# A decoder block on one core: the attention stage's 66 turns written out in place of a loop

## The chip, the cores and the metric

The kernel is one program on one core of a Trainium2 chip. TensorE (PE, with its weight loads as PEld) multiplies matrices, VectorE (DVE), ScalarE (ACT) and GpSimd (POOL) work on elements, and SyncE (SP) issues DMAs. Each engine has a sequencer that runs the engine's own instruction stream, register and wait instructions among it; engines meet by semaphores alone. The metric is the device time of one execution in microseconds (us). Before the change: median 1242.04 us of 3 runs, 1241.2 to 1245.37.

## The reference, cut to what matters

x has 8 batch rows (B = 8) of 128 tokens by 512 features, fp32. Four layers are added to it one after the other: `x = x + L0(x)`, a linear layer with quantised weights; `x = x + L1(x)`, a linear layer with a low-rank adapter by row; `x = x + L2(x)`, attention; `x = x + L3(x)`, a linear layer plus a product with a mask of signs. The attention is what the change touches:

```python
q, k, v = x @ Wq.T, x @ Wk.T, x @ Wv.T       # 32 query heads, 8 key and value heads, of 128
q, k = rope(rmsnorm(q, wq)), rope(rmsnorm(k, wk))
keys, values = cache pages (16 pages x 32 tokens per row) + the 128 new ones
scores = where(valid, q @ keys.T / sqrt(128), -1e30)   # 4 query heads share a key head
out = softmax(scores) @ values @ Wo.T
```

## The kernel before

All four layers are one program. fp32 products are made of three passes: each operand is split into a rounded high part (names with H) and a rest (names with L), and `passes` (line 58) issues high x high, low x high and high x low; all their matmuls carry line 63.

**The attention stage** (`attention`, from line 120) works in turns n = -1 to 65. A turn is one key head (G = 8) of one batch row (B = 8), 64 in all (STEPS), with n = head * 8 + row. Each turn is a software pipeline of four parts at once, chosen by flags: `begins` prepares turn m = n + 1 (projects q, k, v; norm, rotation; transposes; splits), `works` makes the scores and the softmax of turn n, `ends` multiplies the probabilities of turn n - 1 with the values, `outs` projects turn n - 2's result and adds it to `acc`.

**TensorE's order in a full turn** is: scores of head 0 (`score(0)`, line 575; weight load and matmul at line 63, and the wait code at lines 583 to 587), probabilities' transposes (line 604), key and value projection, output projection and the scores of heads 1 to 3 between each other, query projection, then `times_values(0)` to `(4)` (probabilities x values of turn n - 1, 5 blocks of keys; p_o<-MH,vH in the rows) with transposes between, `turn_new_keys` (line 670, scores<-ident,k_rot) ahead of `times_values(3)`, `turn_queries` (line 679, turned<-ident,q_u) ahead of `times_values(4)`, and at last four transposes of the probabilities of turn n (line 604).

**VectorE** does for each head h of 4 `masked_max(h)`: a masked maximum over 640 scores (line 491, reads PSUM and `late`), and then `bias(h)` at line 497, a 128x1 instruction on row_max and q_inv, both in SBUF. `inverse(h)` (line 502) is the reciprocal of a head's sum. Between them lie the low parts: ML of each block of probabilities (line 471), the rotation of q (lines 540 to 544), kL, qL in two pieces (128 and 384 columns, line 471), q_sums (line 561), xL.

**ScalarE** makes exp(h) for each head (line 386), which waits for bias(h), the high parts MH (line 379), kv (406), the sum of squares of k (k_w, 409), kH (440, 442), qH (444), wH (418), xH (369).

**GpSimd** makes in each turn, in this order: vH and vL (lines 285 to 308), k_mean, the rotation of k (318 to 324), k_rot (327), `normalise(0)`, `normalise(1)` (line 294, prob x den_inv, 128x640), the low part of a chunk of weights wL (line 336), `normalise(2)`, q_u (341), `normalise(3)`, q_mean and q_inv (347, 349).

**SyncE** copies in each turn 16 cache pages of turn n + 3 into a buffer in HBM (`copy_pages`, line 90; page numbers are loaded from SBUF), loads k_raw and v_raw of turn n + 2 (lines 243, 245) and a chunk of weights (line 252).

**The order of the work** is written by hand: each engine runs its own function `turn(n, p, outs, ends, works, begins)`. `steps` (line 217) writes out turns -1, 0 and 1, then a hardware loop (`Fori`, line 222) over two turns each for n = 2 to 61, then turns 62 to 65. SyncE has its own loop over RING = 4 turns (line 266). In the loop n is a register expression: waits compare with registers, addresses that depend on n (`bass.ds`) are computed, and on VectorE, ScalarE and GpSimd a wait that has to hold up an engine instruction goes through `hold` (line 205):

```python
if isinstance(value, int):
    wait(engine, semaphore, value)
    return
engine.wait_ge(semaphore, value)     # line 211
engine.sem_inc(passed, 1)            # line 212
```

That is, with a constant it is a plain wait, which is attached to the next instruction; with a register it is a wait instruction of its own that also counts up a semaphore nobody reads.

Stages before (first two layers, lines 950 on) and after (`last_layer`, line 751) are not touched.

Of the kernel before, what the change touches and what calls it, by code (L numbers as in the profile page):

```python
# [18 lines left out]
R = 4  # L19
# [7 lines left out]
STEPS = G * B  # L27
# [90 lines left out]
def attention(nc, acc, xTs, qA, qB, kA, kB, ident, key_no, late_from, pages, wH, wL, wr, wall, kv_cache,  # L118
# [8 lines left out]
    with ctx:  # L127
# [72 lines left out]
        act_passed, pool_passed, dve_passed = sem("act_passed"), sem("pool_passed"), sem("dve_passed")  # L200
# [33 lines left out]
        @block.sync  # L234
        def _(sp):
            copy_pages = page_copier(nc, sp, pages, kv_cache, gathered, pages_copied)

            def load_pages(m, p, slot, times):

                wait(sp, cache_lo, m - 1)  # L240
                wait(sp, v_lo, m - 1)
                sp.wait_ge(pages_copied[slot], 16 * NPAGE * times)
                sp.dma_start(k_raw[p][:, :].rearrange("d (j s) -> d j s", j=NPAGE),
                             gathered[slot, 0, :].rearrange("(j d s) -> d j s", j=NPAGE, d=P)).then_inc(kv_in[p], 16)
                sp.dma_start(v_raw[p][:, :, :],
                             gathered[slot, 1, :].rearrange("(t k d) -> k t d", t=KT, k=P)).then_inc(kv_in[p], 16)
# [24 lines left out]
            for b in range(2):  # L271
                sp.wait_ge(x_lo, STEPS - B // 2 * (1 - b))
                load_mask(sp, mask, mask_rows(xTs), mask_in, b)
            for p in range(2):
                sp.wait_ge(kv_in[p], 32 * STEPS // 2)

        @block.gpsimd
        def _(pool):
# [8 lines left out]
            def turn(n, p, outs, ends, works, begins):  # L287
# [3 lines left out]
                def normalise(h):  # L291

                    hold(pool, pool_passed, inv_ok, n * R + h + 1)
                    done = Gp.tensor_scalar(prob[p][:, h, :], prob[p][:, h, :], den_inv[p][:, h:h + 1], 1.0,  # L294
                                            ALU.mult, ALU.mult)
                    if h == R - 1:
                        done.then_inc(normed, 1)

                if works:

                    if outs:
                        hold(pool, pool_passed, pv_done, (n - 1) * JT)
                    hold(pool, pool_passed, kv_in[p], 32 * (n // 2 + 1))
                    rounded(vH[p][:, KT, :], kv[p][:, 1, :]).then_inc(v_hi, 1)
                    rounded(vH[p][:, 0:KT, :], v_raw[p][:, :, :]).then_inc(v_hi, 1)
                    hold(pool, pool_passed, v_hi, (n + 1) * 2)
                    Gp.tensor_tensor(vL[p][:, KT, :], kv[p][:, 1, :], vH[p][:, KT, :].bitcast(FP32), ALU.subtract)
                    Gp.tensor_tensor(vL[p][:, 0:KT, :], v_raw[p][:, :, :], vH[p][:, 0:KT, :].bitcast(FP32),
                                     ALU.subtract).then_inc(v_lo, 1)
                if begins:  # L310
# [4 lines left out]
                    hold(pool, pool_passed, k_sq, m + 1)  # L315
                    Gp.tensor_scalar(k_mean[:, :], k_sum[:, :], 1.0 / P, EPS, ALU.mult, ALU.add).then_inc(k_mean_ok, 1)
                    hold(pool, pool_passed, k_turned, m)
# [3 lines left out]
                    hold(pool, pool_passed, k_mean_ok, m + 1)  # L321
                    Gp.tensor_tensor(k_inv[:, :], k_mean[:, :], halves[:, 0:1], ALU.pow).then_inc(k_inv_ok, 1)
                    hold(pool, pool_passed, k_parts, (m + 1) * 3)
                    Gp.tensor_tensor(k_u[:, :], k_u[:, :], k_w[:, :], ALU.add).then_inc(k_added, 1)
                    hold(pool, pool_passed, k_added, m + 1)
                    hold(pool, pool_passed, k_inv_ok, m + 1)
                    Gp.tensor_scalar(k_rot[:, :], k_u[:, :], k_inv[:, 0:1], 1.0, ALU.mult, ALU.mult
                                     ).then_inc(k_ready, 1)
                if works:
                    normalise(0)  # L330
                    normalise(1)

                    if not isinstance(n, int) or n < STEPS - 2:
                        at = bass.ds(((n + LEAD) % (2 * CHUNKS)) * CHUNK, CHUNK)
                        hold(pool, pool_passed, w_hi, n + 1)
                        Gp.tensor_tensor(wL[:, at], wr[:, :], wH[:, at].bitcast(FP32), ALU.subtract).then_inc(w_lo, 1)
                    normalise(2)
                if begins:

                    hold(pool, pool_passed, q_parts, m + 1)  # L340
                    Gp.tensor_tensor(q_u[:, :, :], q_u[:, :, :], q_w[:, :, :], ALU.add).then_inc(q_ready, 1)  # L341
                if works:
                    normalise(3)
                if begins:

                    hold(pool, pool_passed, sums_ok, m + 1)
                    Gp.tensor_scalar(q_mean[:, :], q_sums[:, :], 1.0, P * EPS, ALU.mult, ALU.add).then_inc(q_mean_ok, 1)  # L347
                    hold(pool, pool_passed, q_mean_ok, m + 1)
                    Gp.tensor_tensor(q_inv[q][:, :], q_mean[:, :], halves[:, :], ALU.pow).then_inc(q_inv_ok, 1)

            steps(pool, turn)

        @block.scalar
        def _(act):
# [10 lines left out]
            def place_row(m, parity):  # L365


                hold(act, act_passed, q_done, m - 1)
                A.copy(xH[parity][:, :, :], xTs[:, :, bass.ds((m % B) * P, P)]).then_inc(x_hi, 1)

            def turn(n, p, outs, ends, works, begins):
# [18 lines left out]
                if begins and (not isinstance(m, int) or m + 1 < STEPS):  # L390
                    place_row(m + 1, p)
                if is_turn(n, 0):
                    x2_block(1)
                if works:
                    soft(0)
                if is_turn(n, 1):
                    copy_row(4)
# [12 lines left out]
                if is_turn(n, 1):  # L410
                    copy_row(5)
                if works:
                    soft(1)
                    if not isinstance(n, int) or n < STEPS - 2:

                        at = bass.ds(((n + LEAD) % (2 * CHUNKS)) * CHUNK, CHUNK)
                        hold(act, act_passed, w_in, 16 * (n + 1))
                        A.copy(wH[:, at], wr[:, :]).then_inc(w_hi, 1)
                if is_turn(n, 0):
                    x2_block(2)  # L420
                if is_turn(n, 1):
# [3 lines left out]
                if is_turn(n, 1):  # L425
# [5 lines left out]
                if is_turn(n, 0):  # L431
# [4 lines left out]
                if begins:  # L436

                    hold(act, act_passed, kv_in[q], 32 * (m // 2 + 1))
# [9 lines left out]
                if is_turn(n, -1):  # L448
# [14 lines left out]
            steps(act, turn)  # L463

        @block.vector
        def _(dve):
# [11 lines left out]
            def turn(n, p, outs, ends, works, begins):  # L478
# [8 lines left out]
                def masked_max(h):  # L487

                    s = scores[h % 2][:, :, 0:HALF]
                    hold(dve, dve_passed, scored, n * R + h + 1)  # L490
# [3 lines left out]
                    if h == 0:  # L494
                        hold(dve, dve_passed, q_inv_ok, n + 1)
# [8 lines left out]
                if works:  # L504
                    hold(dve, dve_passed, late_ok, n + 1)
                    masked_max(0)
                if begins and (not isinstance(m, int) or m + 1 < STEPS):
                    low_row(m + 1, p)
                if is_turn(n, -1):
# [56 lines left out]
                if is_turn(n, 1):  # L566
# [4 lines left out]
            steps(dve, turn)  # L571

        @block.tensor
        def _(pe):
            def turn(n, p, outs, ends, works, begins):
# [3 lines left out]
                def score(h):  # L579
# [6 lines left out]
                    if not (isinstance(n, int) and n == 0 and h < 2):  # L586
# [95 lines left out]
                if is_turn(n, -1):  # L682
                    for b in range(4):
                        turn_row(b)
                if is_turn(n, 0):
# [3 lines left out]
                if is_turn(n, 1):  # L689
# [5 lines left out]
                if is_turn(n, 1):  # L695
# [7 lines left out]
                if is_turn(n, 0):  # L703
                    x2(2)
                if is_turn(n, 1):
# [3 lines left out]
                if is_turn(n, 1):  # L709
# [7 lines left out]
                if is_turn(n, -1):  # L717
                    x2(0)
                if is_turn(n, 0):
                    x2(3)  # L720
                if is_turn(n, 1):
# [15 lines left out]
                if is_turn(n, -1):  # L737
# [4 lines left out]
            steps(pe, turn)  # L742
# [835 lines left out]
```

## Time and profile before

| | |
|---|---|
| median of 3 runs | 1242.04 us (1241.2 to 1245.37) |
| profiled execution: time, span | 1242.09 us, 1240.2 us |
| mean granted TensorE clock | 0.991 of full speed |
| instructions in the span | 30619 |
| PE busy | 1197.5 us (97%), 6896 matmuls |
| DVE busy | 997.7 us (80%) |
| POOL busy | 836.6 us (67%) |
| ACT busy | 781.5 us (63%) |
| attention, n = 2 to 61 | 139.58 to 1152.11 us of the span |

Times of rows are microseconds from the span's start unless marked ns. A busy time counts the engine's own instructions, not those of its sequencer. Instructions are pipelined, so the next one's start may lie before the end of the one before.

### The profile page before, as it was taken

The numbers are of one execution on the slowest core, as the hardware profiler recorded it, in microseconds if no ns is written. First come the engines' busy times: TensorE is split into PE (matmuls) and PEld (weight loads), VectorE is DVE, ScalarE is ACT, GpSimd is POOL, SyncE is SP. The second block draws the span as 40 slices with busy tenths as digits, with TensorE's granted clock in tenths as the row PEclk, the third lists the DMA queues.
The fourth block names the chain that finished last, engine by engine and source line by source line (L and its number), as shares of the span: only waits on it lengthen the run. The fifth ranks groups of instructions, "written<-read, shape, count | busy, mean of one in ns | idle before, by whom it ended". The sixth has DMA issues, their size and how long they took to land. (4 is left out here: it accounts for less than half of the span.)

```text
span 1240.2 us, 30619 instructions
## 1 busy us (share of the span) xinstructions
PE 1197.5 (97%) x6896; PEld 1035.7 (84%) x6896; DVE 997.7 (80%) x2215; ACT 781.5 (63%) x1635; POOL 836.6 (67%) x1260
## 2 busy tenths in 40 slices
PE   6859999999999999999999999999999999999978
PEld 4748788888888888888888888888888888888856
DVE  7854788888888888888888888888888888888759
ACT  5524666666666666666666666666666666666634
POOL 4206777777877777777777777777777777777632
PEclk9979999999999999999999999999999999999999
DMA  5232322333322333322333322333332333333124
GB/s 178 82 95 58 82 68 81 86 85 86 85 70 78 86 85 86 85 71 78 85 86 85 86 71 76 85 86 85 86 80 68 86 85 86 85 79 87 60 97 175
DMA packets 234856, 106.63 MB, mean 86 GB/s; under 512 B 152657, under 2 KB 218450, under 8 KB 234706
## 3 DMA queue, kind: packets, MB, share of 16 engines
q1 hardware_dynamic: 233680, 106.20, 31.9%
q10 hardware_dynamic: 1154, 0.18, 0.1%
q8 instruction: 9, 0.15, 0.0%
q14 instruction: 13, 0.11, 0.0%
HBM read 104.20 MB, written 35.65 MB: 113 GB/s over the span
## 5 line engine op out<-in xcount | busy, mean ns | idle before, releaser
L386 ACT ACTIVATE prob<-scores,bias,q_inv 128x640 f32<-128x640 f32 x256 | 227.1, 887 | 296.3 <-DVE bias L497 296.3
L471 DVE TENSOR_TENSOR ML<-turned,MH 128x512 fp32r<-128x512 f32 x320 | 220.7, 691 | 103.6 <-ACT MH L379 100.8
L491 DVE CUSTOM_DVE_ANT_0 scores<-scores,late 128x640 f32<-128x640 f32 x256 | 211.8, 827 | 48.3 <-PE scores L63 40.3
L294 POOL TENSOR_SCALAR prob<-prob,den_inv 128x640 f32<-128x640 f32 x256 | 206.4, 806 | 19.1 <-DVE den_inv L502 15.9
L379 ACT CAST MH<-turned 128x512 fp32r<-128x512 f32 x320 | 179.3, 583 | 24.9 <-PE turned L604 24.9
L604 PE MATMUL turned<-ident,prob 128*128 128x128 f32 x1280 | 191.4, 272 | 0.0
L604 PEld LDWEIGHTS turned<-ident,prob 128*128 128x128 f32 x1280 | 159.1, 140 | 26.6 <-DVE ML L471 0.3
L63 PE MATMUL p_q<-wH,xH 128*128 (+1 forms) x512 | 178.3, 348 | 0.5 <-ACT kv L406 0.5
L63 PE MATMUL p_q<-wH,xL 128*128 (+1 forms) x512 | 173.2, 338 | 0.0
L63 PE MATMUL p_q<-wL,xH 128*128 (+1 forms) x512 | 172.5, 337 | 0.0
L63 PE MATMUL scores<-kH,qH 128*128 128x320 f32 x512 | 169.1, 330 | 1.5 <-DVE qL L471 1.4
L63 PE MATMUL scores<-kL,qH 128*128 128x320 f32 x512 | 158.3, 309 | 0.0
L63 PE MATMUL scores<-kH,qL 128*128 128x320 f32 x512 | 157.8, 308 | 0.0
L63 PE MATMUL p_o<-MH,vH 128*128 128x512 f32 x320 | 147.0, 459 | 2.5 <-DVE ML L471 1.9
L63 PE MATMUL p_o<-ML,vH 128*128 128x512 f32 x320 | 125.8, 393 | 0.0
L63 PE MATMUL p_o<-MH,vL 128*128 128x512 f32 x320 | 125.8, 393 | 0.0
L341 POOL TENSOR_TENSOR q_u<-q_u,q_w 128x512 f32<-128x512 f32 x64 | 83.3, 1302 | 55.2 <-DVE q_u L544 55.2
L63 PEld LDWEIGHTS scores<-kH,qH 128*128 128x128 f32 x512 | 96.2, 188 | 18.6 <-issue 11.0
L347 POOL TENSOR_SCALAR q_mean<-q_sums 128x4 f32<-128x4 f32 x64 | 12.4, 194 | 145.9 <-DVE q_sums L561 145.9
L63 PE MATMUL p_o<-wH,MH 128*128 (+1 forms) x268 | 106.0, 396 | 2.0 <-DVE ML L471 1.9
L63 PEld LDWEIGHTS p_q<-wL,xH 128*128 128x128 f32 x512 | 97.3, 190 | 10.6
L63 PE MATMUL p_o<-wH,ML 128*128 (+1 forms) x268 | 105.8, 395 | 0.0
(249 smaller groups left out, 2865.8 us busy)
## 6 DMA issues: line engine op xcount, KB each, us to landing
gathered<-in_kv_cache SPq DMA_DIRECT2D x1024, 32.0 KB, 2.0
wr<-in_wall SPq DMA_DIRECT2D x64, 320.0 KB, 3.2
k_raw<-gathered SPq DMA_DIRECT2D x64, 256.0 KB, 3.0
v_raw<-gathered SPq DMA_DIRECT2D x64, 256.0 KB, 3.8
xTs<-in_mask SPq DMA_DIRECT2D x4, 1024.0 KB, 8.2
raw_mask<-in_mask SPq DMA_DIRECT2D x4, 1024.0 KB, 6.5
xTs<-in_xT SPq DMA_DIRECT2D x2, 1024.0 KB, 11.1
out<-y SPq DMA_DIRECT2D x8, 256.0 KB, 2.2
```

What stands on the lines that cost most here:

```text
L63: return nc.tensor.matmul(o, l, r, start=start, stop=stop)
L294: done = Gp.tensor_scalar(prob[p][:, h, :], prob[p][:, h, :], den_inv[p][:, h:h + 1], 1.0, ALU.mult, ALU.mult)
L341: Gp.tensor_tensor(q_u[:, :, :], q_u[:, :, :], q_w[:, :, :], ALU.add).then_inc(q_ready, 1)
L347: Gp.tensor_scalar(q_mean[:, :], q_sums[:, :], 1.0, P * EPS, ALU.mult, ALU.add).then_inc(q_mean_ok, 1)
L379: A.copy(ptH[j % 3][:, :], turned[BANK[j]][:, :]).then_inc(pt_hi, 1)
L386: A.activation(prob[p][:, h, :].rearrange("p (a k) -> p a k", a=2), scores[h % 2][:, :, 0:HALF], ACT.Exp, bias=bias[p][:, h:h + 1], scale= ...
L471: return V.tensor_tensor(o, full, high.bitcast(FP32), ALU.subtract)
L491: V.tensor_tensor_reduce(out=s, in0=s, in1=late[:, :, :], scale=1.0, scalar=LOWEST, op0=ALU.subtract, op1=ALU.max, accum_out=row_max[:, h: ...
L604: last = nc.tensor.transpose(turned[BANK[j]][:, h * P:(h + 1) * P], prob[buffer][:, h, j * P:(j + 1) * P], ident[:, :])
```

## The change

The turns of every engine are written out by a Python loop; n is an int everywhere. With it, `hold`, its three semaphores and `is_turn` go, every value waited for becomes a constant and every address fixed. The order of the work on each engine, the tiles and the DMAs are the same. SyncE's loop over four turns is written out as well. The diff, cut to its core:

```diff
-        act_passed, pool_passed, dve_passed = sem("act_passed"), sem("pool_passed"), sem("dve_passed")
...
-        def hold(engine, passed, semaphore, value):
-            if isinstance(value, int):
-                wait(engine, semaphore, value)
-                return
-            engine.wait_ge(semaphore, value)
-            engine.sem_inc(passed, 1)
-
-        def is_turn(n, which):
-            return isinstance(n, int) and n == which
-
-        def steps(engine, turn):
-            turn(-1, 1, False, False, False, True)
-            turn(0, 0, False, False, True, True)
-            turn(1, 1, False, True, True, True)
-            with engine.Fori(1, STEPS // 2 - 1) as i:
-                turn(i * 2, 0, True, True, True, True)
-                turn(i * 2 + 1, 1, True, True, True, True)
-            turn(STEPS - 2, 0, True, True, True, True)
-            turn(STEPS - 1, 1, True, True, True, False)
-            turn(STEPS, 0, True, True, False, False)
-            turn(STEPS + 1, 1, True, False, False, False)
+        def steps(turn):
+            for n in range(-1, STEPS + 2):
+                turn(n, n % 2, n >= 2, 1 <= n <= STEPS, 0 <= n < STEPS, n + 1 < STEPS)
...
             turn(0, 0)
-            with sp.Fori(0, (STEPS - 4) // RING) as i:
-                for r in range(1, RING + 1):
-                    turn(i, r)
+            for n in range(1, STEPS - 3):
+                turn(n // RING, n % RING)
...
-                    hold(pool, pool_passed, inv_ok, n * R + h + 1)
+                    wait(pool, inv_ok, n * R + h + 1)
...
-                    hold(dve, dve_passed, scored, n * R + h + 1)
+                    wait(dve, scored, n * R + h + 1)
...
-                        hold(dve, dve_passed, q_inv_ok, n + 1)
+                        wait(dve, q_inv_ok, n + 1)
...
-                hold(act, act_passed, q_done, m - 1)
+                wait(act, q_done, m - 1)
...
-                    if not (isinstance(n, int) and n == 0 and h < 2):
+                    if n * R + h >= 2:
                         pe.wait_ge(exp_done, n * R + h - 1)
...
-            steps(pe, turn)
+            steps(turn)
```

All other `hold` calls (17 a turn on GpSimd, 6 on VectorE, 3 on ScalarE) become `wait` in the same way, and `is_turn(n, k)` becomes `n == k`.

## Rows read from the trace of the kernel before

**Rows 1.** The page: busy us (share of the span) xinstructions.
```profile
PE 1197.5 (97%) x6896; PEld 1035.7 (84%) x6896; DVE 997.7 (80%) x2215; ACT 781.5 (63%) x1635; POOL 836.6 (67%) x1260
```

**Rows 2.** Stretches (turns 2-61, 61, 62): us, busy (x) by engine, PEclk, DMA.
```profile
139.58:1152.11 1012.53, 1012.53 (x6001) 887.12 (x6000) 841.36 (x1921) 672.59 (x1441) 752.95 (x1140) 1.00 0.32 83
...
1135.32:1152.11 16.79, 16.79 (x101) 14.79 (x100) 13.92 (x33) 11.12 (x25) 12.54 (x19) 1.00 0.57 168
1152.11:1169.27 17.16, 17.06 (x103) 14.78 (x101) 13.59 (x32) 10.00 (x23) 10.82 (x18) 1.00 0.01 3
```

**Rows 3.** Waits of the span: us in total, times, longest us.
```profile
PEld scores L63 <- issue: 11.0, 60, 0.2
```

**Rows 4.** Timeline, a loop turn's start: start us, us, instruction [idle before <-releaser].
```profile
409.32 0.75 DVE L471 TENSOR_TENSOR qL<-turned,qH 128x128 fp32r<-128x128 f32 x2
...
409.74 0.19 PEld L63 LDWEIGHTS scores<-kH,qH 128*128 128x128 f32 x1 [0.18 <-issue]
```

**Rows 5.** Tile qL, lines 587 and 212 in the loop: ns min/median/max.
```profile
L471 DVE TENSOR_TENSOR qL<-turned,qH x4: 292/420/547, 409.3 to 426.4; 128x128 fp32r<-128x128 f32 x2, 128x384 fp32r<-128x384 f32 x2
...
L587 PEldq FUSED_REGOPS  x58: 42/42/42, 173.4 to 1135.2; - x58
...
L212 POOLq EVENT_SEMAPHORE  x986: 17/17/17, 174.4 to 1149.0; - x198
```

**Rows 6.** Timeline, the start of turn 62.
```profile
1151.77 0.76 DVE L471 TENSOR_TENSOR qL<-turned,qH 128x128 fp32r<-128x128 f32 x2
...
1152.11 0.19 PEld L63 LDWEIGHTS scores<-kH,qH 128*128 128x128 f32 x1
```

**Rows 7.** Timeline, a loop turn (first score product at 409.75), GpSimd and VectorE.
```profile
418.15 0.37 POOL L327 TENSOR_SCALAR k_rot<-k_u,k_inv 128x128 f32<-128x128 f32 x1 [0.31 <-POOL k_u L324]
418.50 0.81 POOL L294 TENSOR_SCALAR prob<-prob,den_inv 128x640 f32<-128x640 f32 x1
...
418.39 0.16 DVE L497 SCALAR_TENSOR_TENSOR bias<-row_max,q_inv 128x1 f32<-128x1 f32 x1
```

**Rows 8.** Tile bias over 58 loop turns: ns min/median/max.
```profile
L497 DVE SCALAR_TENSOR_TENSOR bias<-row_max,q_inv x232: 158/160/217, 176.1 to 1147.3; 128x1 f32<-128x1 f32 x116
```

**Rows 9.** Timeline, turn 62 (first score product at 1152.11), GpSimd and VectorE.
```profile
1160.53 0.80 POOL L294 TENSOR_SCALAR prob<-prob,den_inv 128x640 f32<-128x640 f32 x1
...
1160.61 0.73 DVE L497 SCALAR_TENSOR_TENSOR bias<-row_max,q_inv 128x1 f32<-128x1 f32 x1
...
1164.44 0.16 DVE L497 SCALAR_TENSOR_TENSOR bias<-row_max,q_inv 128x1 f32<-128x1 f32 x1
```

**Rows 10.** Timeline, turn 1, VectorE and GpSimd.
```profile
129.34 0.56 DVE L497 SCALAR_TENSOR_TENSOR bias<-row_max,q_inv 128x1 f32<-128x1 f32 x1
...
132.99 0.80 POOL L294 TENSOR_SCALAR prob<-prob,den_inv 128x640 f32<-128x640 f32 x1
```

**Rows 11.** Timeline, ML(3) and times_values(3) in a loop turn, and the latter in turn 62.
```profile
423.33 0.69 DVE L471 TENSOR_TENSOR ML<-turned,MH 128x512 fp32r<-128x512 f32 x1
...
424.15 0.47 PE L63 MATMUL p_o<-MH,vH 128*128 128x512 f32 x1
...
1166.87 0.50 PE L63 MATMUL p_o<-MH,vH 128*128 128x512 f32 x1
```

**Rows 12.** Timeline, a loop turn, GpSimd and VectorE.
```profile
232.75 0.82 POOL L294 TENSOR_SCALAR prob<-prob,den_inv 128x640 f32<-128x640 f32 x1
...
232.74 0.20 DVE L497 SCALAR_TENSOR_TENSOR bias<-row_max,q_inv 128x1 f32<-128x1 f32 x1
```

**Rows 13.** Timeline, turn 2, GpSimd and VectorE.
```profile
142.13 0.63 POOL L285 TENSOR_SCALAR vH<-v_raw 128x512 fp32r<-128x512 f32 x1
...
142.15 0.61 DVE L497 SCALAR_TENSOR_TENSOR bias<-row_max,q_inv 128x1 f32<-128x1 f32 x1
```

**Rows 14.** The page: TensorE's instruction queue (packets, MB); gathers (KB each, us to landing).
```profile
q8 instruction: 9, 0.15, 0.0%
...
gathered<-in_kv_cache SPq DMA_DIRECT2D x1024, 32.0 KB, 2.0
```

More of the change, by code:

```diff
@@ L314, in turn @@
                     b_ = kB[:, row, :].rearrange("p o d -> p (o d)")
-                    hold(pool, pool_passed, k_sq, m + 1)
+                    wait(pool, k_sq, m + 1)
                     Gp.tensor_scalar(k_mean[:, :], k_sum[:, :], 1.0 / P, EPS, ALU.mult, ALU.add).then_inc(k_mean_ok, 1)
-                    hold(pool, pool_passed, k_turned, m)
+                    wait(pool, k_turned, m)
                     Gp.tensor_tensor(k_u[:, :], kv[q][:, 0, :], a, ALU.mult).then_inc(k_parts, 1)
@@ L331, in turn @@
                     normalise(1)
-                    if not isinstance(n, int) or n < STEPS - 2:
+                    if n < STEPS - 2:
                         at = bass.ds(((n + LEAD) % (2 * CHUNKS)) * CHUNK, CHUNK)
-                        hold(pool, pool_passed, w_hi, n + 1)
+                        wait(pool, w_hi, n + 1)
                         Gp.tensor_tensor(wL[:, at], wr[:, :], wH[:, at].bitcast(FP32), ALU.subtract).then_inc(w_lo, 1)
@@ L338, in turn @@
                 if begins:
-                    hold(pool, pool_passed, q_parts, m + 1)
+                    wait(pool, q_parts, m + 1)
                     Gp.tensor_tensor(q_u[:, :, :], q_u[:, :, :], q_w[:, :, :], ALU.add).then_inc(q_ready, 1)
@@ L344, in turn @@
                 if begins:
-                    hold(pool, pool_passed, sums_ok, m + 1)
+                    wait(pool, sums_ok, m + 1)
                     Gp.tensor_scalar(q_mean[:, :], q_sums[:, :], 1.0, P * EPS, ALU.mult, ALU.add).then_inc(q_mean_ok, 1)
-                    hold(pool, pool_passed, q_mean_ok, m + 1)
+                    wait(pool, q_mean_ok, m + 1)
                     Gp.tensor_tensor(q_inv[q][:, :], q_mean[:, :], halves[:, :], ALU.pow).then_inc(q_inv_ok, 1)
-            steps(pool, turn)
+            steps(turn)
         @block.scalar
@@ L388, in soft @@
                                  accum_out=den[p][:, h:h + 1]).then_inc(exp_done, 1)
-                if begins and (not isinstance(m, int) or m + 1 < STEPS):
+                if begins and m + 1 < STEPS:
                     place_row(m + 1, p)
-                if is_turn(n, 0):
+                if n == 0:
                     x2_block(1)
@@ L413, in turn @@
                     soft(1)
-                    if not isinstance(n, int) or n < STEPS - 2:
+                    if n < STEPS - 2:
                         at = bass.ds(((n + LEAD) % (2 * CHUNKS)) * CHUNK, CHUNK)
-                        hold(act, act_passed, w_in, 16 * (n + 1))
+                        wait(act, w_in, 16 * (n + 1))
                         A.copy(wH[:, at], wr[:, :]).then_inc(w_hi, 1)
-                if is_turn(n, 0):
+                if n == 0:
                     x2_block(2)
-                if is_turn(n, 1):
+                if n == 1:
                     copy_row(6)
@@ L436, in turn @@
                 if begins:
-                    hold(act, act_passed, kv_in[q], 32 * (m // 2 + 1))
+                    wait(act, kv_in[q], 32 * (m // 2 + 1))
                     wait(act, scored, m * R)
@@ L462, in _ @@
             A.activation(table_out[:, :], ident[:, 0:1], ACT.Exp).then_inc(table_in, 1)
-            steps(act, turn)
+            steps(turn)
         @block.vector
@@ L504, in turn @@
                 if works:
-                    hold(dve, dve_passed, late_ok, n + 1)
+                    wait(dve, late_ok, n + 1)
                     masked_max(0)
-                if begins and (not isinstance(m, int) or m + 1 < STEPS):
+                if begins and m + 1 < STEPS:
                     low_row(m + 1, p)
-                if is_turn(n, -1):
+                if n == -1:
                     for b in range(4):
@@ L570, in _ @@
             low_row(0, 0)
-            steps(dve, turn)
+            steps(turn)
         @block.tensor
@@ L716, in turn @@
                     project_q()
-                if is_turn(n, -1):
+                if n == -1:
                     x2(0)
-                if is_turn(n, 0):
+                if n == 0:
                     x2(3)
-                if is_turn(n, 1):
+                if n == 1:
                     pe.wait_ge(row_out, B)
@@ L740, in turn @@
                     turn_probs(n, p, 0)
-            steps(pe, turn)
+            steps(turn)
 def load_mask(sp, mask, raw_mask, mask_in, b):
```

42 lines of the change are left out of this document (21 added, 21 removed).

## The prediction

> **What bounds the kernel now.** I read the page's busy shares and slices first: TensorE is busy 97% of the span, so the other engines count only where TensorE waits for them [rows 1]. Then the table of stretches: from the first loop turn (n = 2) to n = 62 TensorE is busy in 1012.53 of 1012.53 us at full clock, 60 turns of 16.876 us [rows 2]. (Busy spans overlap, so this table hides short stalls.) Then the list of waits: the only TensorE wait that recurs is the weight load of the first score product, 60 times, 11.0 us in all, put down to "issue" [rows 3].
>
> The timeline of one turn start shows what it is [rows 4]. VectorE's first piece of qL starts at 409.32; a piece of 128 columns takes 292 ns [rows 5], so it ends at 409.61. The score's weights load at 409.74, after 0.18 us of idleness and 0.13 us after qL is there. Between them stands a register instruction of 42 ns, the one at line 587 that computes the count for exp_done and that itself holds the wait for qL; it occurs in each loop turn [rows 5].
>
> The turn after the loop, n = 62, already is what the change makes of every turn, less the upkeep of weights, xH and xL: written out, waits for constants. It is the best witness, and it says two things.
>
> **Part 1: TensorE's wait for constants (gain).** At its start qL begins at 1151.77, ends at 1152.06, and the weights load at 1152.11: 0.05 us instead of 0.13 [rows 6]. The interval that contains this start and otherwise a loop turn is 16.79 us, against 16.876 in the mean: 0.086 less [rows 2]. 60 starts (n = 2 to 61) gain 60 x 0.086 = 5.2 us. The rest of the wait stays, being ScalarE's and VectorE's rounding.
>
> **Part 2: holds and register work go from VectorE, ScalarE and GpSimd.** In 58 loop turns GpSimd ran 986 separate wait instructions at line 212, 17 a turn, VectorE 6, ScalarE 3 [rows 5]. They all lie beside TensorE's work, so removing them is worth nothing by itself. But they set the order in which two engines come together. bias(2), VectorE's tiny instruction for head 2 at line 497 (128x1, two inputs in SBUF), follows masked_max(2). On GpSimd k_rot is followed by normalise(0) of line 294, 0.81 us. In a loop turn bias(2) starts at 418.39 and normalise(0) at 418.50: bias is first and takes 0.16 us [rows 7], as it does nearly always in the loop: median 160 ns, maximum 217 [rows 8]. Written out, both come earlier, GpSimd by more: its k_rot no longer waits 0.31 us for its own k_u. In turn 62 normalise(0) starts at 1160.53 and bias(2) at 1160.61; now bias takes 0.73 us and ends with normalise(0) [rows 9]. In turn 1, written out too, but with weights and xL, it is again second, and takes 0.56 us [rows 10]. Measured from the turn's first score product, bias(2) is at 8.64 in the loop and 8.50 in turn 62, normalise(0) at 8.75 and 8.42.
>
> What follows bias(2) is serial: exp(2), MH, ML, masked_max(3), bias(3), exp(3) at line 386, MH(3), ML(3), and ML(3) releases TensorE's times_values(3). In the loop ML(3) ends at 424.02 and the product starts at 424.15; 0.13 us, of which 0.05 are the way from end to start as in Part 1, so some 0.08 to spare [rows 11]. Counted from the turn's first score product it starts at 14.40; in turn 62, at 1166.87, it starts at 14.76, 0.36 us later, with the same work ahead of it: TensorE has stood still. The whole turn, with its cheap start of the next one in it, takes 17.16 us [rows 2]. What turn 62 lacks does not touch this: xH and xL are done before exp(1), the rounding of wH stands in ScalarE's wait for bias(2), and wL comes after normalise(1). By this alone the new time is 1242.09 (the profiled execution) - 1012.53 + 60 x 17.16 - 0.09 (the start of turn 2) = 1259.1 us.
>
> **Part 3: the same meeting once more, at head 3.** This one turn 62 can't show, as it has no wL. With wL (line 336) between normalise(1) and normalise(2), GpSimd's path from the end of a late bias(2) is in turn 1: end at 129.90, normalise(2) at 132.99, with normalise(1) and wL between, that is 3.09 us [rows 10]. VectorE's path is in turn 62: end at 1161.34, bias(3) at 1164.44, that is 3.10 us [rows 9]. (In turn 1 row copies delay it.) So bias(3) comes 0.01 us after normalise(2). The nearest rows on both sides: VectorE first by 0.01 us (232.74 against 232.75) took 0.20 us, hardly held [rows 12]; GpSimd first by 0.02 us (142.13 against 142.15) made bias take 0.61 us [rows 13]. If GpSimd wins, bias(3) ends with normalise(2), 3.09 + 0.80 = 3.89 us after bias(2), instead of 3.10 + 0.16 = 3.26: 0.63 us later. No slack is left in the path to times_values(3), so TensorE waits 0.63 us more in each turn; GpSimd's q_u and normalise(3) shift with it and still end before their users. 60 x 0.63 = 37.8 us, time 1296.9. Ends of this term: 0 and +37.8. I take +37.8, because the estimate lies nearer to the row in which GpSimd won.
>
> The Trainium skill (SBUF — State Buffer, "Who interferes with whom") says that a VectorE instruction with two SBUF inputs contends with a GpSimd instruction that reads SBUF, and that whoever issues first keeps the shared ports for its whole instruction. The trace agrees, with 0.73, 0.56 and 0.61 us instead of 0.16 [rows 9, 10, 13]. By its rule of first issue alone, the 0.01 us would decide for GpSimd, and the time would be the 1296.9; by the row of 232.74 with its 0.01 us the other way, taken as a tie that VectorE wins, it would be 1259.1.
>
> **Part 4: addresses, SyncE, instruction supply.** Register work on matmul addresses costs TensorE nothing now (1012.53 of 1012.53 busy) and gains nothing. SyncE issues 16 gathers a turn (1024 in all [rows 14]) with register work ahead of each; cheaper, it issues earlier, and its loads run a turn or more ahead of their users as they are, so nothing is released. The last term is the supply of instructions: the loop's were fetched once, now all 60 turns' must be. TensorE's instruction queue moved 9 packets for the whole kernel [rows 14]. It executed 13,792 matmuls and weight loads [rows 1], of which 60 x 202 = 12,120 in loop turns [rows 2]; written down were 13,792 - 12,120 + 404 (the loop's two turns) = 2,076, so 230 to a packet; the other 11,716 come to some 51 packets more. I take 0, since turn 62 has no stall but the 0.36 us explained, and turns 0 to 3 ran through new code; the upper bound is the landing of a small gather, 2.0 us, unhidden each time [rows 14]: +102 us.
>
> **Rivals.**
> A. Only the gain. If bias(2) keeps its place ahead of normalise(0), 5.2 us are won: 1236.9 us, faster. This decides from 0.08 us: so much earlier would bias(2) have to be, or so much later normalise(0). For it speaks that two engines' starts are compared; against it, both written-out turns show GpSimd first.
> B. Only the first meeting is lost: 1259.1. For it: the second rests on 0.01 us.
> C. Both are lost: 1296.9. My forecast.
> B/C. The order at head 3 changes from turn to turn: about half way, 1278. In the loop, starts repeat within some 0.02 us, which is as large as the lead.
> D. Instruction supply adds stalls to B or C, up to the bound above; say 1310 and more. Against it: turns 62 and 2 to 3.
> E. The change doesn't do what it says (the 0.13 us stays, for example since the wait is again a separate instruction, and nothing shifts on GpSimd): 1242. Against it: turn 62.
>
> **How the numbers follow.** C 0.47, B 0.23, B/C 0.09, A 0.13, E 0.03, D 0.05. The predicted time is C's, 1296 (the parts are rounded to 0.01 us a turn, which is 0.6 us in the sum). The range of 1254 to 1303 holds B, B/C and C with 2 to 6 us on their outer sides and leaves out A, E and D, 0.21. C's own range is 1290 to 1303. Faster by over 0.3% (3.7 us; less can't be told from no change here) is A: 0.13; within 0.3% E and a bit of A: 0.04; slower: 0.83. The profiled execution, 1242.09 us, is the median (1242.04) but for 0.05, so nothing is converted.
>
> **What would show it.** Part 1: score weights load 0.05 us after qL's first piece in every turn. Part 2: the list of lines gives bias (line 497 before) a mean well above 160 ns; bias(2) about 0.73 us, ending with normalise(0); TensorE 0.36 us idle or more before times_values(3) in each turn, released by VectorE's ML. Part 3: bias(3) about 0.79 us, ending with normalise(2), turns of 17.78 us (17.16 if only Part 2 holds, 16.79 in A). Part 4: many more packets on the instruction queue, and no stall on TensorE that is without a releaser. I am wrong if bias stays at 160 ns everywhere.

## The result, and the profile after

The changed kernel takes 1258.12 us in the median of 4 runs (1256.55 to 1259.94), beside 1243.38 for 4 runs of the kernel before: a ratio of 1.0119, interval 1.0094 to 1.0145. The forecast was 1296 us in a range of 1254 to 1303. The direction held and the range held the time, but the loss is 15 us and not 54. Rival B of the prediction, at 1259.1 us, is what happened.

The profiled execution took 1256.55 us, 14.46 more than the one of before. The first view is the page: span, busy shares, and the two instruction queues.

```profile
span 1254.8 us, 24073 instructions
PE 1209.7 (96%) x6896; PEld 1036.6 (83%) x6896; DVE 993.6 (79%) x2215; ACT 779.9 (62%) x1635; POOL 853.6 (68%) x1260
q8 instruction: 56, 0.92, 0.3%
q14 instruction: 76, 0.62, 0.2%
```

The work is the same [rows 1] and TensorE's share is one point lower. The stretch from the first score product of n = 2 to that of n = 62 (columns as in [rows 2]):

```profile
138.96:1165.88 1026.92, 1023.88 (x6002) 886.87 (x6001) 837.22 (x1921) 670.92 (x1441) 769.99 (x1140) 1.00 0.34 83
```

60 turns in 1026.92 us instead of 1012.53: 14.39 of the 14.46 us are here, at full clock, 17.115 us a turn instead of 16.876. TensorE is no longer busy in all of it. What it waits for in this stretch (us in total, times, longest):

```profile
PEld p_o L63 <- DVE ML L449: 24.5, 60, 1.0
PEld turned L582 <- POOL prob L272: 0.5, 2, 0.3
```

The "issue" wait of 11.0 us at the score products [rows 3] is gone from this list, which leaves out waits under 0.15 us: TensorE still idles 0.10 us at a turn's start in the mean, instead of 0.18. A new wait has come: the product before which ML is awaited, once in each of the 60 turns. The timeline of turn 17 (first score product at 395.44) shows the whole chain:

```profile
403.79 0.80 POOL L272 TENSOR_SCALAR prob<-prob,den_inv 128x640 f32<-128x640 f32 x1
403.95 0.65 DVE L475 SCALAR_TENSOR_TENSOR bias<-row_max,q_inv 128x1 f32<-128x1 f32 x1
...
407.67 0.80 POOL L272 TENSOR_SCALAR prob<-prob,den_inv 128x640 f32<-128x640 f32 x1
407.70 0.17 DVE L475 SCALAR_TENSOR_TENSOR bias<-row_max,q_inv 128x1 f32<-128x1 f32 x1
...
409.38 1.29 DVE L449 TENSOR_TENSOR ML<-turned,MH 128x512 fp32r<-128x512 f32 x2 [0.18 <-ACT MH L357]
410.13 0.19 PEld L63 LDWEIGHTS p_o<-MH,vH 128*128 128x128 f32 x1 [0.39 <-DVE ML L449]
410.13 0.50 PE L63 MATMUL p_o<-MH,vH 128*128 128x512 f32 x1
...
412.18 0.76 DVE L449 TENSOR_TENSOR qL<-turned,qH 128x128 fp32r<-128x128 f32 x2
412.53 0.19 PEld L63 LDWEIGHTS scores<-kH,qH 128*128 128x128 f32 x1
```

normalise(0) starts at 403.79 and bias(2), 0.16 us after it, takes 0.65 us and ends with it; in the loop it took 0.16 to 0.20 [rows 7, 8]. times_values(3) starts at 410.13, 14.69 after the turn's first product instead of 14.40 [rows 11]. The next turn's score weights load at 412.53, 0.06 us after the first piece of qL ends (412.18 + 0.29). And normalise(2) starts at 407.67, ahead of bias(3) at 407.70, yet bias(3) takes 0.17 us: here the prediction had the opposite. In one turn of the 60, n = 37 (first product at 737.57), it came as predicted:

```profile
749.81 0.82 POOL L272 TENSOR_SCALAR prob<-prob,den_inv 128x640 f32<-128x640 f32 x1
749.83 0.80 DVE L475 SCALAR_TENSOR_TENSOR bias<-row_max,q_inv 128x1 f32<-128x1 f32 x1
...
752.89 0.19 PEld L63 LDWEIGHTS p_o<-MH,vH 128*128 128x128 f32 x1 [1.03 <-DVE ML L449]
```

bias(3) is held for 0.80 us, TensorE waits 1.03 instead of 0.39, and the turn takes 17.73 us instead of the median 17.10.

### The profile page after: what moved, and what is told of

Read it like the earlier page. It is cut to its first block and busy times, and to the rows that moved or that the text cites. A ratio compares the mean times of both kernels' runs of the same rounds, so it can differ in the third digit from the quotient of the medians.

```text
span 1254.8 us, 24073 instructions
## 1 busy us (share of the span) xinstructions
PE 1209.7 (96%) x6896; PEld 1036.6 (83%) x6896; DVE 993.6 (79%) x2215; ACT 779.9 (62%) x1635; POOL 853.6 (68%) x1260
## 5 line engine op out<-in xcount | busy, mean ns | idle before, releaser
L449 DVE TENSOR_TENSOR ML<-turned,MH 128x512 fp32r<-128x512 f32 x320 | 214.6, 687 | 126.8 <-ACT MH L357 126.8
L63 PE MATMUL p_q<-wH,xH 128*128 128x256 f32 (+1 forms) x512 | 177.8, 347 | 0.5 <-ACT kv L384 0.5
L63 PE MATMUL p_q<-wH,xL 128*128 128x256 f32 (+1 forms) x512 | 172.6, 337 | 0.0
L63 PE MATMUL p_q<-wL,xH 128*128 128x256 f32 (+1 forms) x512 | 172.2, 336 | 0.0
L63 PE MATMUL p_o<-wH,MH 128*128 128x512 f32 x268 | 106.0, 396 | 1.5 <-DVE ML L449 1.4
L63 PE MATMUL p_o<-wH,ML 128*128 128x512 f32 x268 | 105.8, 395 | 0.0
L63 PEld LDWEIGHTS p_q<-wL,xH 128*128 128x128 f32 x512 | 96.7, 189 | 10.5
```

The costliest lines, as they stand in the source:

```text
L63: return nc.tensor.matmul(o, l, r, start=start, stop=stop)
L449: return V.tensor_tensor(o, full, high.bitcast(FP32), ALU.subtract)
```

## The experiments

Theory 1 is the prediction's: the loss is VectorE's two-tensor bias instruction held by a GpSimd instruction that started first. Theory 2 is that written-out instructions cost TensorE time by themselves. Theory 3 (SyncE's pace) came up on the way. Times of turns are means over n = 2 to 61 unless said otherwise, and positions in a turn count from its first score product.

**e1: TensorE alone written out.**

```diff
 # before.py, tensor engine only (written_out is the changed kernel's Python loop)
-            steps(pe, turn)
+            written_out(turn)
```

> The kernel before with TensorE's turns alone written out; VectorE, ScalarE, GpSimd and SyncE keep the loop, and the first three their separate waits. Theory 1 (the loss comes from normalise(0) of GpSimd starting ahead of VectorE's bias(2)): the two keep the order of the loop, bias(2) stays at 0.16 to 0.20 us, only the 0.086 us per turn start are won, the profiled execution takes 1236 to 1238 us, 5 less than before. Theory 2 (TensorE's own written-out instructions cost it time, through their supply): TensorE has them all here, 50 or so packets on its instruction queue, so most of the loss of the change is here too: 1253 us or more.

Measured: 1253.41 us (1249.44 to 1258.59), ratio 1.0081, interval 1.0061 to 1.0102. By the total theory 2 is right and theory 1 wrong. The trace, of the slowest of the 6 runs (1258.59 us), says something else. Turns 3 to 21 take 16.77 to 16.85 us, bias(2) 0.16 to 0.21, all as theory 1 has it. From turn 22 on 20 single turns take 17.5 to 18.5 us, and what is late first in them is on ScalarE (timeline of turn 38, first product at 754.16; SPq is SyncE's queue):

```profile
759.61 0.35 SPq L256 DMA_DIRECT2D wr<-in_wall  x1
763.87 0.73 ACT L422 CAST wH<-wr 128x640 f32 x1 [2.03 <-DMA wr<-in_wall]
```

The weights are issued 5.4 us into the turn, land 3 us and more later, and wH, which stands ahead of exp(2) on ScalarE, starts at 9.7 instead of 7.5. The issue has slipped: measured from the turn's first product it is at -3.7 us in turn 5, -0.3 in turn 11, +3.6 in turn 20, +5.1 in turn 26. In the kernel before it stays between -4.6 and -3.7 from turn 5 on, in the changed kernel at -4.8 in nearly all turns.

Most of the price of a late wH is paid at another place, by the mechanism of theory 1 at head 3. In turn 28 (first product at 581.72) wH starts only 0.84 us late and exp(2) 0.17, but bias(3), as late as that, now comes behind normalise(2):

```profile
593.76 0.80 POOL L298 TENSOR_SCALAR prob<-prob,den_inv 128x640 f32<-128x640 f32 x1
593.84 0.73 DVE L501 SCALAR_TENSOR_TENSOR bias<-row_max,q_inv 128x1 f32<-128x1 f32 x1
...
596.83 0.19 PEld L63 LDWEIGHTS p_o<-MH,vH 128*128 128x128 f32 x1 [0.79 <-DVE ML L475]
```

bias(3) ends with normalise(2), and the turn takes 17.51 us, 0.7 more. In 15 of the 20 long turns it is the same: they take 17.50 to 17.53 us whether exp(2) was 0.2 or 0.7 us late. These 15 make 10.5 of the 17 us that the long turns lose; in the other five wH itself is later still.

**e2: GpSimd alone written out.**

```diff
-            steps(pool, turn)
+            written_out(turn)
```

> The kernel before with GpSimd's turns alone written out. Theory 1: GpSimd is no longer slowed by its separate waits, k_rot ends about 0.3 us earlier and normalise(0) starts at some 8.35 us after the turn's first score product, ahead of bias(2) at 8.65, which then ends with it at 9.15 instead of 8.81. That is 0.34 us late with 0.08 to spare, so 0.26 us of idle TensorE in each of 60 turns: 15.6 us more, 1256 to 1260. Theory 2: TensorE's program is as before, so is the time: 1242.

Measured: 1252.91 us (1252.54 to 1253.82), ratio 1.0080, interval 1.0064 to 1.0097. TensorE's program is untouched and 10 us are lost, against theory 2. But theory 1's place was wrong too: bias(2) takes 0.16 us, since k_rot doesn't end earlier. Two other meetings appear, here in turn 18 (first product at 410.74):

```profile
413.30 0.62 POOL L289 TENSOR_SCALAR vH<-v_raw 128x512 fp32r<-128x512 f32 x1
413.32 0.60 DVE L501 SCALAR_TENSOR_TENSOR bias<-row_max,q_inv 128x1 f32<-128x1 f32 x1
...
417.10 0.46 POOL L322 TENSOR_TENSOR k_u<-kv,kA 128x128 f32<-128x128 f32 x1
417.13 0.45 DVE L501 SCALAR_TENSOR_TENSOR bias<-row_max,q_inv 128x1 f32<-128x1 f32 x1
```

bias(0) is held by the rounding of v and bias(1) by k_u: medians over the turns are 599 and 406 ns. TensorE waits for exp(1) ahead of the score of head 3, 0.08 to 0.18 us in each turn and 7.6 us in all, of the 11 us that the 60 turns lose; in the kernel before it doesn't wait there. So the mechanism is the same, at another pair. Which pair meets depends on which engine is shifted against which; it can't be read from the engine's own program. No run took the holds out of this kernel, so here the cause is read from the trace alone.

**e3: the changed kernel with normalise(0) behind bias(2).**

```diff
                     wait(pool, inv_ok, n * R + h + 1)
+                    if h == 0:
+                        wait(pool, bias_ok, n * R + 3)
```

> The changed kernel with one edit: GpSimd's normalise(0) waits for bias(2) of the same turn too. Theory 1: bias(2) goes back to 0.16 us, normalise(0) starts at 8.70 after the turn's first score product instead of 8.35, as late as in the loop before; the stall ahead of times_values(3) (0.28 us) goes, the turn takes 16.79 to 16.82 us, and the profiled execution 1237 us. Theory 2: nothing comes back, 1256; the wait on GpSimd may add a little.

Measured: 1237.03 us (1236.25 to 1238.42), ratio 0.9955, interval 0.9941 to 0.9968. The same meeting in this kernel's timeline (turn 17), and its stretch of the 60 turns:

```profile
398.82 0.16 DVE L477 SCALAR_TENSOR_TENSOR bias<-row_max,q_inv 128x1 f32<-128x1 f32 x1
...
399.15 1.59 POOL L274 TENSOR_SCALAR prob<-prob,den_inv 128x640 f32<-128x640 f32 x2 [0.47 <-DVE bias L477]
```

```profile
138.50:1145.94 1007.44, 1007.44 (x6003) 886.96 (x6001) 791.05 (x1921) 672.09 (x1441) 767.71 (x1140) 1.00 0.35 85
```

GpSimd waits 0.47 us, bias(2) takes 0.16, and the turn 16.791 us. One wait on an engine that isn't the bound turns the loss of 15 us into a gain of 5. Everything is written out here, TensorE's 56 packets of instructions included, so theory 2 is out.

**e4: a memset ahead of bias(3).**

```diff
                     dve.wait_ge(row_max_ok, n * R + h + 1)
+                    if h == 3:
+                        V.memset(spare[:, :], 0.0)
```

> The changed kernel with one edit: a memset of 128x1 on VectorE ahead of bias(3), between its wait for the row maximum and bias(3) itself, so that bias(3) starts some 0.06 to 0.1 us later. If VectorE now wins the meeting with normalise(2) by a margin that small (it starts 0.02 to 0.03 us after it and still takes 0.17 us in all turns but one), it loses now in every turn: bias(3) takes 0.7 us, the turn 17.7 us, and the time is 1256 + 60 x 0.6 = 1292 us. If the meeting at head 3 is not decided by the starts (VectorE wins it for another reason), only the 0.1 us are added to a path without slack: 1256 + 6 = 1262 us.

Measured: 1273.7 us (1270.97 to 1276.54), ratio 1.0253, interval 1.0231 to 1.0276; neither figure of the expectation. In 25 of 60 turns bias(3) was held (0.78 us), in the others not. A held one (turn 5) and a free one (turn 8):

```profile
203.36 0.82 POOL L273 TENSOR_SCALAR prob<-prob,den_inv 128x640 f32<-128x640 f32 x1
203.40 0.78 DVE L478 SCALAR_TENSOR_TENSOR bias<-row_max,q_inv 128x1 f32<-128x1 f32 x1
203.43 0.06 DVE L477 MEMSET spare<- 128x1 f32 x1
...
255.23 0.81 POOL L273 TENSOR_SCALAR prob<-prob,den_inv 128x640 f32<-128x640 f32 x1
255.27 0.16 DVE L478 SCALAR_TENSOR_TENSOR bias<-row_max,q_inv 128x1 f32<-128x1 f32 x1
255.29 0.06 DVE L477 MEMSET spare<- 128x1 f32 x1
```

In both bias(3) is recorded 0.04 us after normalise(2), and the outcomes differ. The memset, which the program has ahead of bias(3), is recorded behind its start, and didn't move that start. So a lead of this size, as the trace records it, doesn't tell who wins.

**e5: TensorE and SyncE written out, the other three in the loop.**

```diff
-            steps(pe, turn)
+            written_out(turn)
...
-            with sp.Fori(0, (STEPS - 4) // RING) as i:
-                for r in range(1, RING + 1):
-                    turn(i, r)
+            for n in range(1, STEPS - 3):
+                turn(n // RING, n % RING)
```

> The kernel before with TensorE's and SyncE's turns written out, the other three in the loop. Run e1 took TensorE's turns alone: it ran at 16.81 us a turn up to turn 21, and then ScalarE's rounding of the weights (wH) began 1 to 2 us late in many turns. Theory 3: SyncE's loop can't keep the shorter turn; its lead is used up by turn 21 and the weights come late. Then SyncE written out cures it: all turns 16.79 to 16.83 us, wH never late, 1237 to 1239 us. Theory 4: something else in TensorE's written-out turns does it (supply of instructions, for one): as e1, 1250 to 1258 us.

Measured: 1239.56 us (1238.67 to 1240.94), ratio 0.9971, interval 0.9961 to 0.9981; 16.81 us a turn, none above 16.98, and wH never waits for its weights inside the turns. The only difference from e1 is SyncE's program, so the 14 us between e1 and e5 come from SyncE's loop, by way of wH and, in most long turns, of the meeting at head 3.

**e6: the kernel of e3 with SyncE's loop back.**

```diff
-            for n in range(1, STEPS - 3):
-                turn(n // RING, n % RING)
+            with sp.Fori(0, (STEPS - 4) // RING) as i:
+                for r in range(1, RING + 1):
+                    turn(i, r)
```

> The kernel of e3 (changed kernel, normalise(0) behind bias(2)) with SyncE's turns back in their loop, TensorE, VectorE, ScalarE and GpSimd written out. Theory 3: SyncE's loop falls behind after some 20 turns, wH is late from there on, and the time goes to 1242 or more, up to e1's 1253; the turns ahead of it take 16.79 us. Theory 4 (SyncE has no part in it): 1237, as e3.

Measured: 1247.89 us (1245.72 to 1253.43), ratio 1.0054, interval 1.0033 to 1.0074: 11 us more than e3. The issue of the weights slips from -3.9 us (turn 5) to +2.6 (turn 26), and 12 turns from turn 34 on take 17.39 us or more. Eight of them take 17.39 to 17.41: bias(3) ends with normalise(2) in them too. The list of SyncE's waits (us in total, times, longest us) has one line for room in wr, which GpSimd's wL gives free; it shows how much spare time SyncE has. Before:

```profile
SPq L59 <- POOL wL L336: 11.5, 15, 6.9
```

The changed kernel:

```profile
SPq L59 <- POOL wL L314: 82.6, 61, 6.5
```

e1:

```profile
SPq L59 <- POOL wL L340: 11.8, 3, 6.9
```

e5:

```profile
SPq L59 <- POOL wL L339: 68.5, 61, 6.9
```

e6:

```profile
SPq L59 <- POOL wL L317: 9.0, 3, 7.4
```

Before, SyncE waited in 15 turns, 4.6 us without the longest: it was all but saturated at 16.876 us a turn. Written out it waits in every turn, 1.0 us each in e5 (61.6 us in 60, without the longest) and 1.3 in the changed kernel.

Why its loop falls behind, the traces show in the main. SyncE's program in e1 is the one of before, but TensorE's instruction queue, q8, moves 56 packets instead of 9. DMA issues of SyncE that overlap in time with one of these packets are often long (e1; the packet starts within 428.9 to 429.1):

```profile
428.56 2.25 SPq L249 DMA_DIRECT2D v_raw<-gathered  x1
```

```profile
q8 instruction: 1, 0.02, 41.3%
```

In the kernel before, this issue takes 1.13 us in the median. In turns 3 to 60 of e1 24 issues of single gathers take over 0.62 us (the usual time is 0.553), and all 24 overlap with a packet of q8; of the 897 others 38 do. Between turns 5 and 26 the overlapping issues take 8.1 us more than the usual ones, and 21 turns that are 0.067 us shorter ask for another 1.4 us: 9.5 us, less up to 1.6 us for the little time to spare that it had before (4.6 us in 60 turns); the issue slipped 8.8. In e6 the same sum is 4.7 + 1.8 = 6.5 us, less up to 1.6, and it slipped 6.5. So these packets go with most of the slip.

**e7: the kernel of e3, with TensorE's first score product released earlier.** qL isn't read until the second product, so the wait for it moves there.

```diff
                     if h == 0:
-                        pe.wait_ge(q_lo0, n + 1)
                         pe.wait_ge(cache_lo, n + 1)
                         pe.wait_ge(k_lo, n + 1)
+                        pe.wait_ge(q_hi, n + 1)
...
+                        matmul(nc, o, qH[:, s], kH[:, k], True, False)
+                        if h == 0 and a == 0:
+                            pe.wait_ge(q_lo0, n + 1)
+                        matmul(nc, o, qL[:, s], kH[:, k], False, False)
+                        last = matmul(nc, o, qH[:, s], kL[:, k], False, True)
```

> The kernel of e3 with TensorE's first score product of a turn (kH, qH) released by ScalarE's q_hi and VectorE's k_lo and cache_lo; the wait for VectorE's first piece of qL stands ahead of the second product, which is the first that reads it. In e3 TensorE idles some 0.1 us at each turn start, the last recurring stall. If qH is there in time, that goes: 16.69 to 16.75 us a turn, 60 to 64 times 0.04 to 0.1 us, so 1231 to 1235 us. If only ScalarE's end sets the start or the second product waits as long as the first did, 1237 as e3.

Measured: 1230.13 us (1228.54 to 1231.4), ratio 0.9895, interval 0.9879 to 0.9912; 16.657 us a turn, 0.134 less than e3 and a little under the 16.69 to 16.75 expected. TensorE's idle time at a turn's start goes from 0.11 us in the mean to 0.002. The turn start at n = 17:

```profile
390.33 0.59 ACT L424 CAST qH<-turned 128x512 fp32r<-128x512 f32 x1 [0.66 <-PE turned L664]
390.95 0.76 DVE L451 TENSOR_TENSOR qL<-turned,qH 128x128 fp32r<-128x128 f32 x2 [0.32 <-ACT qH L424]
391.17 0.19 PEld L63 LDWEIGHTS scores<-kH,qH 128*128 128x128 f32 x1
...
391.29 0.19 PEld L63 LDWEIGHTS scores<-kH,qL 128*128 128x128 f32 x1
```

The first weights load at 391.17, while VectorE is still at the first piece of qL (390.95 to 391.24).

**e8: bias(3) delayed by a copy that it waits for and reads.**

```diff
+                    if h == 3:
+                        V.tensor_copy(spare[:, :], top).then_inc(spare_ok, 1)
+                        dve.wait_ge(spare_ok, n + 1)
+                        top = spare[:, :]
```

> The changed kernel with one edit: VectorE copies row_max of head 3 to another tile and waits for that copy before bias(3), which delays bias(3) by 0.1 us or more, unlike the memset of e4, which left its recorded start where it was (12.25 us after the turn's first score product) and yet turned 25 of 60 meetings. Theory 1: normalise(2) of GpSimd now wins in all 60 turns (or the copy itself is held by it), bias(3) ends with it at 13.05, the turn takes 17.7 us, 1254 + 2 + 59 x 0.6 = 1292 us. If meetings at head 3 are decided by something other than the order, a part of the turns only, as in e4: 1262 to 1280.

Measured: 1295.0 us (1293.66 to 1295.41), ratio 1.0419, interval 1.0402 to 1.0435; 17.739 us a turn. The timeline of one turn, and the tile over the whole kernel (ns min/median/max):

```profile
630.60 0.81 POOL L274 TENSOR_SCALAR prob<-prob,den_inv 128x640 f32<-128x640 f32 x1
630.63 0.15 DVE L479 COPY spare<-row_max 128x1 f32<-128x1 f32 x1
630.82 0.60 DVE L482 SCALAR_TENSOR_TENSOR bias<-spare,q_inv 128x1 f32<-128x1 f32 x1
```

```profile
L482 DVE SCALAR_TENSOR_TENSOR bias<-spare,q_inv x64: 159/599/609, 114.2 to 1231.8; 128x1 f32<-128x1 f32 x64
```

bias(3) is held in all 60 turns and ends with normalise(2). The copy just ahead, with one input, isn't held at all (0.15 us, while normalise(2) runs). This is what the forecast of 1296 us described, brought about by the delay.

**e9: bias with one tensor input.** q_inv becomes a scalar operand per partition.

```diff
-                    V.scalar_tensor_tensor(bias[p][:, h:h + 1], row_max[:, h:h + 1], -1.0, q_inv[p][:, h:h + 1],
-                                           ALU.mult, ALU.mult).then_inc(bias_ok, 1)
+                    V.tensor_scalar(bias[p][:, h:h + 1], row_max[:, h:h + 1], -1.0, q_inv[p][:, h:h + 1],
+                                    ALU.mult, ALU.mult).then_inc(bias_ok, 1)
```

> The changed kernel with one edit: VectorE's bias(h) written as tensor_scalar (one tensor from SBUF, row_max; q_inv of the head as a scalar operand per partition) in place of scalar_tensor_tensor (two tensors from SBUF). GpSimd's order stays as in the change, normalise(0) still starts ahead of bias(2) and normalise(2) ahead of bias(3). If it is the second tensor operand that makes bias wait for GpSimd's whole instruction, no bias is held any more: 0.06 to 0.2 us for all four, 16.79 us a turn, 1237 us, as e3 without its gate. If any read of two SBUF operands, or any VectorE instruction, is held, bias(2) keeps its 0.65 us and the time its 1256 to 1258.

Measured: 1237.94 us (1235.96 to 1239.13), ratio 0.9968, interval 0.9956 to 0.9979; 16.791 us a turn. The meeting at head 2 and the tile over the whole kernel (ns min/median/max):

```profile
399.33 0.80 POOL L272 TENSOR_SCALAR prob<-prob,den_inv 128x640 f32<-128x640 f32 x1
399.44 0.21 DVE L475 TENSOR_SCALAR bias<-row_max,q_inv 128x1 f32<-128x1 f32 x1
```

```profile
L475 DVE TENSOR_SCALAR bias<-row_max,q_inv x256: 212/214/216, 105.2 to 1174.2; 128x1 f32<-128x1 f32 x128
```

GpSimd is first, as in the changed kernel, and bias(2) isn't held: 212 to 216 ns for all 256, where the two-tensor form took 158 to 796 in the changed kernel. The new form is 0.05 us longer when nothing is in its way, and that is hidden. The Trainium skill (SBUF — State Buffer, "Who interferes with whom") says that a VectorE instruction with at most one SBUF input, outside its two-port modes, doesn't contend with GpSimd. If e9's form runs outside those modes, and q_inv as an operand per partition isn't such an input, that rule leaves no bias held in e9, and the trace agrees: 216 ns at most.

**e10: e9 with the early first product of e7, no gate.**

```diff
 # e7 with e9's form of bias
-                    if h == 0:
-                        wait(pool, bias_ok, n * R + 3)
```

> The kernel of e9 with the early first score product of e7, no gate on GpSimd. If e9's form frees bias, this is e7 without its gate: 16.66 us a turn or a little less (bias(0) and bias(1), 0.18 and 0.30 us in e7, are free as well), 1228 to 1231 us. If it doesn't, e7's gain stands alone: 1256 - 8 = 1248 us or more.

Measured: 1228.47 us (1228.04 to 1231.26), ratio 0.9892, interval 0.9877 to 0.9907; 16.654 us a turn, the same as e7 within their spread. It is faster than both kernels: by 1.1% than the one before, measured beside it, and by some 30 us than the changed one.

## Why the prediction was wrong, step by step

**Part 1, TensorE's wait for constants: right.** The weights load 0.06 us after qL's first piece, and where nothing else is late (e3, e9) a turn takes 16.791 us. That is 1012.53 - 1007.44 = 5.1 us for 60 turns, where 5.2 were predicted. Most of it is TensorE's own: with TensorE alone written out (e1, turns 3 to 21) a turn takes 16.81 us, 0.07 less. e3's 1237.03 us is rival A's 1236.9.

**Part 2, the meeting at head 2: right in mechanism, place and nearly in size.** GpSimd was first by 0.12 to 0.16 us in each of turns 3 to 61, bias(2) took 0.65 us (0.73 predicted), times_values(3) started at 14.69 (14.76 predicted), the turn took 17.10 us in the median (17.16 predicted). e3 shows the cause by the order of the two, e9 by the form with one tensor input. By this part alone the sum was 1259.1 us, for the profiled execution; that took 1256.55, as a turn took 0.045 us less than in the sum. The median of the runs is 1258.12.

**Part 3, the meeting at head 3: this step failed.** The positions were right: bias(3) was put 0.01 us after normalise(2) and came 0.01 to 0.03 after. The price was right: 17.78 us a turn and 1296.9 us were worked out, e8 shows 17.74 and 1295.0, and turn 37 shows 17.73. What failed was the choice between the ends, "I take +37.8, because the estimate lies nearer to the row in which GpSimd won". The two rows behind it were one tie for each side [rows 12, 13], and 0.01 or 0.02 us in recorded starts decides nothing. VectorE won 59 of the 60, so the term of +37.8 us came to 0.6. Two outcomes 38 us apart hung on this, and the one was given 0.47 and the other 0.23 for no better reason than this nearness.

**Part 4.** Instruction supply to TensorE: right. Its queue moved 56 packets (9 + 51 = 60 predicted), and e3, with the same 56, has TensorE busy in all of 1007.44 us. What the prediction didn't ask is whom these packets disturb: SyncE's DMA issues get longer under them. For SyncE it put 0, and in the changed kernel that holds, as its written-out issues have more than 1 us a turn to spare. But the 5 us of Part 1 are to be had only with SyncE written out too: with its loop, e1 and e6 lose 14 and 11 us against e5 and e3. The kernel before gave a hint that wasn't read: SyncE's few waits for room.

**What stays open.** Why VectorE wins the tie at head 3 in 59 turns and loses turn 37, and why 25 turns are held in e4. GpSimd's wL, which reads SBUF too, ends within 0.04 us of both starts there (in the changed kernel 12.25 to 12.29 us into the turn), so three instructions meet and not two; no run took wL away. And how a packet of TensorE's instructions lengthens an issue of SyncE. The overlap holds in every run looked at: 36 long gather issues in the changed kernel, 33 in e3, 38 in e5, 24 in e6, 24 in e1 and 1 before, every one of them beside a packet of q8. But not every packet has a long issue beside it, and no run moved the packets by themselves.

## What to carry to other kernels

Before engines are sped up off the critical path, list VectorE's instructions with two tensors in SBUF and GpSimd's long ones, and work out in which order each pair will start; the cheapest cure was the form with one tensor input, which makes the order irrelevant, the second a wait on the engine with spare time. Where two outcomes hang on a lead smaller than the scatter of such ties, give them even chances and keep a range that holds both. And look at which queue has no waits left: SyncE's few waits for room said that it would be the next bound. In e1 exp(2) was late by 0.2 us through it, and the turn lost 0.7, because the order of such a pair had turned.

## What the runs showed of the hardware

- For the form with two tensor inputs the undecided band is at most some 0.13 us wide. In the kernel before, the changed one, e1, e2, e4 and e8 (turns 3 to 61) bias(2) and bias(3) kept their time whenever recorded 0.05 us or more ahead of GpSimd's normalise, and were held to its end whenever recorded 0.08 us or more behind its start. Between, both occurred: ahead by 0.028 us and held (0.83 us, e2, 5 turns), behind by 0.045 and free (e4). The same recorded lead doesn't settle it either: 0.016 us behind, bias(3) was free in the changed kernel (7 turns) and held for 0.80 us in e6 (turn 44). The instruction in the way can be the one ahead of normalise: in turn 23 of e3 bias(3) starts 0.44 us before normalise(2) and takes 0.48 us, to the end of wL. The Trainium skill (Perfetto Trace Analysis, "DVE / Act Engine Instruction") says that the start which the profiler reports is that of execution, and that the reading of operands starts before it. That would allow such a band; no run here shows when the reading starts.
- The hold lasts for the rest of GpSimd's instruction, although VectorE's has only 128x1 elements: 0.65, 0.60 and 0.80 us. A copy with one input ran in 0.15 us in the same place (e8).
- Packets of one engine's instruction queue go with longer DMA issues on another: with TensorE written out, every gather issue over 0.62 us (24 in e1, 36 in the changed kernel, 0.553 usual) overlaps with a packet of TensorE's instructions.
- Register work costs SyncE 103 ns ahead of a gather in its loop and 55 ns with fixed addresses (medians); with 16 gathers a turn that is 0.8 us, beside the 1.0 to 1.3 us a turn that it then waits.
- A stream that just keeps pace shows no cost until its lead is used up. e1 ran 19 turns (3 to 21) at 16.81 us in the mean before the first late one, so a short trial of that kernel would have shown a gain.
